# Graph convolution: the last projections in banks that the mixing does not use, and the last batch in two halves

**Trace summary.** How to read it: one execution, slowest core, us unless ns; L and a number is a source line. 1 busy time by engine, 2 the same in 40 slices (tenths; PEclk the granted TensorE clock), 3 DMA queues, 4 the chain that set the end, 5 groups by cost and what they waited for, 6 DMA issues and landing times.

```text
span 371.5 us, 11068 instructions
## 1 busy us (share of the span) xinstructions
PE 350.3 (94%) x3254; PEld 233.4 (63%) x3254; DVE 244.4 (66%) x698; ACT 238.9 (64%) x402; POOL 214.7 (58%) x205
## 2 busy tenths in 40 slices
PE   2389999999999999999998999999999999999996
PEld 0368888787888888899996444444444444444442
DVE  4888888888888856799856545455554545555442
ACT  1998999898989893488889444444344443444430
POOL 0689999999999998210303535444443444434430
PEclk9999999999999999999999999999999999999999
DMA  7353343344333114000000365566655576656722
GB/s 231 124 163 116 123 159 113 113 116 153 126 113 113 57 38 189 2 2 4 2 4 2 113 223 184 197 188 226 217 183 195 195 226 204 193 190 203 226 113 113
DMA packets 26450, 50.64 MB, mean 136 GB/s; under 512 B 1728, under 2 KB 1856, under 8 KB 26432
## 3 DMA queue, kind: packets, MB, share of 16 engines
q1 hardware_dynamic: 26432, 50.40, 41.4%
HBM read 33.62 MB, written 16.78 MB: 136 GB/s over the span
## 4 chain that ended last, share of the span: by engine, by line
PE 91%; ACT 3%; DMA 2%; DVE 2%; issue 1%; SPq 0%; ACTq 0%; DVEq 0%
PE gram L1006 11%; PE gram L1008 11%; PE gram L1007 11%; PE gram L909 10%; PE bank L873 8%; PE gram L916 6%; PE gram L914 6%; PE cross L911 4%; PE own_bank L1008 4%; PE own_bank L1006 4%; PE own_bank L1007 4%; DMA x_ring<-in_x_dram 2%; PE bank L937 2%; PE bank L938 2%; PE bank L939 2%; PE small L892 2%
## 5 line engine op out<-in xcount | busy, mean ns | idle before, releaser
L335 POOL TENSOR_TENSOR parts<-wide,parts 128x512 f32 x64 | 74.0, 1159 | 101.7 <-ACT parts L413 101.7
L413 ACT ACTIVATE parts<-wide 128x512 f32 (+1 forms) x64 | 40.4, 634 | 85.4 <-DVE wide L823 85.4
L315 POOL TENSOR_TENSOR parts<-wide,parts 128x512 f32 (+1 forms) x64 | 75.4, 1182 | 4.1 <-ACT parts L376 4.1
L834 DVE SCALAR_TENSOR_TENSOR h_ring<-gram,out_scale,x_ring 128x512 f32<-128x512 f32 x48 | 36.0, 751 | 63.4 <-PE gram L1008 63.4
L909 PE MATMUL gram<-parts 128*128 (+4 forms) x256 | 76.5, 300 | 0.0
L310 POOL TENSOR_TENSOR squares_lo<-squares 128x512 f16<-128x512 f32 x64 | 68.0, 1062 | 11.2 <-ACT squares L370 11.2
L1006 PE MATMUL gram<-an_hi,parts 128*128 128x512 f16 x192 | 72.8, 379 | 1.5 <-ACT parts L409 1.5
L1008 PE MATMUL gram<-an_lo,parts 128*128 128x512 f16 x192 | 72.8, 379 | 0.0
L1007 PE MATMUL gram<-an_hi,parts 128*128 128x512 f16 x192 | 72.8, 379 | 0.0
L911 PE MATMUL cross<-parts 128*128 (+1 forms) x256 | 56.1, 219 | 0.0
L362 ACT ACTIVATE h_ring<-x_ring,shift,inv 128x512 f32<-128x512 f32 x64 | 51.2, 799 | 3.7 <-DVE shift L553 3.7
(11 more groups left out here) (149 smaller groups left out, 683.9 us busy)
## 6 DMA issues: line engine op xcount, KB each, us to landing
x_ring<-in_x_dram SPq DMA_DIRECT2D x63, 512.0 KB, 3.9
out_dram<-h_ring SPq DMA_DIRECT2D x31, 512.0 KB, 3.0
x_ring<-in_x_dram SPq DMA_DIRECT2D x2, 256.0 KB, 2.7
out_dram<-h_ring SPq DMA_DIRECT2D x2, 256.0 KB, 2.1
w<-in_adj_dram SPq DMA_DIRECT2D x1, 64.0 KB, 6.1
bias_t<-in_L_gnn_bias_dram SPq DMA_DIRECT2D x1, 0.5 KB, 6.4
```

Source lines behind the costliest of these rows:

```text
L315: nc.gpsimd.tensor_tensor(parts[:, b, 1, :], wide[:, k], parts[:, b, 0, :], ALU.subtract).then_inc(lo_ready, 1)
L335: nc.gpsimd.tensor_tensor(parts[:, b, 1, :], wide[:, k], parts[:, b, 0, :], ALU.subtract).then_inc(xw_lo, 1)
```

**Starting point.**

| what | before |
| --- | --- |
| profiled execution: its own time / span | 373.27 / 371.5 us |
| busy: TensorE, VectorE, ScalarE, GpSimd | 350.3, 244.4, 238.9, 214.7 us |
| TensorE clock granted | full in every slice |
| mixing, 202.20 to 368.20 us: TensorE busy, matmuls | 165.92 us, 768 |
| store of 256 KB, from issue to landing | 2.1 us |

**Task.**

```python
# x (64, 128, 512) float32: batch, length, nodes; adj (128, 128) is used as the weight; bias (128,)
h = jnp.maximum(_layernorm(x, axis=-1), 0.0)
xn = jnp.transpose(h, (2, 0, 1))                       # nodes, batch, length
x_norm = xn / jnp.maximum(jnp.linalg.norm(xn, axis=-1, keepdims=True), 1e-12)
mean_sim = jnp.einsum('nbl,mbl->nm', x_norm, x_norm) / B
# keep the int(0.3 * 512) most similar other nodes of each row, zero elsewhere
A = jnp.where(mask, mean_sim, 0)
deg = A.sum(axis=0)
dinv = jnp.where(deg > 0, jax.lax.rsqrt(deg), 0)
An = dinv[:, None] * A * dinv[None, :]
xw = jnp.einsum('nbl,lo->nbo', xn, weight)             # projection
out = jnp.einsum('sd,sbl->dbl', An, xw) + bias         # mixing
return x + jnp.transpose(out, (1, 2, 0))
```

**Patch.** The projections from batch 4 on turn through the same four banks in another order, so that batches 60 and 61 lie in `gram[0]` and `gram[2]` and batches 62 and 63 in `bank[0]` and `bank[1]`. The mixing waits for 62 copies, and for all 64 only ahead of the last batch. ScalarE's first four upper halves go ahead of copies 60 to 63; before, two went ahead of copies 62 and 63 and two followed. The last batch is mixed by 24 matmuls of 256 columns into `own_bank` and `bank[0]`, added in two instructions and stored in two transfers of 128 KB; the last four mixings stand outside the loop.

```diff
-    COPIED_STD, COPIED_DEG, COPIED_AN, COPIED_HI = 5, 45, 52, 62
+    COPIED_STD, COPIED_DEG, COPIED_AN, COPIED_HI = 5, 45, 52, 60
...
+        last_bank, halves = (own_bank, bank[0]), (slice(0, N // 2), slice(N // 2, N))
...
-            return bank[b % 2] if b < 4 else (bank[0], bank[1], gram[0], gram[2])[b % 4]
+            return bank[b % 2] if b < 4 else (gram[0], gram[2], bank[0], bank[1])[b % 4]
...
-            for j in range(G):
+            for j in range(G - 1):
                 sp.wait_ge(last_added, j + 1)
                 sp.dma_start(out[B - G + j], h_ring[:, NS - 1, j]).then_inc(stored[NS - 1], 16)
+            for h in range(2):
+                sp.wait_ge(last_added, G + h)
+                sp.dma_start(out[B - 1][:, halves[h]], h_ring[:, NS - 1, G - 1, halves[h]]).then_inc(stored[NS - 1], 16)
...
-            for b in range(B - COPIED_HI, AHEAD):
-                xw_hi_part(b, b % 4)
...
-                scale_and_add(b, b, last_added if b >= B - G else added)
+                if b < B - 1:
+                    scale_and_add(b, b, last_added if b >= B - G else added)
+            for h in range(2):
+                dve.wait_ge(mixed, B + h)
+                nc.vector.scalar_tensor_tensor(out=h_ring[:, NS - 1, G - 1, halves[h]], in0=last_bank[h][:, halves[h]],
+                                               scalar=out_scale[:], in1=x_ring[:, NS - 1, G - 1, halves[h]],
+                                               op0=ALU.mult, op1=ALU.add).then_inc(last_added, 1)
...
             def project(b):
-                if b >= 8:
+                if b >= 6:
                     pe.wait_ge(xw_kept, b - 3)
-                elif 2 <= b < 6:
+                elif 2 <= b < 4:
                     pe.wait_ge(xw_kept, b - 1)
...
-            def mix(b, i):
-                to = mix_bank[i % MIX_BANKS]
+            def mix(b, i, to=None, part=slice(0, N)):
+                if to is None:
+                    to = mix_bank[i % MIX_BANKS]
...
-                    nc.tensor.matmul(to[:], parts[:, b, 0, cols], an_hi[:, c], start=c == 0, stop=False)
-                    nc.tensor.matmul(to[:], parts[:, b, 1, cols], an_hi[:, c], start=False, stop=False)
-                    last = nc.tensor.matmul(to[:], parts[:, b, 0, cols], an_lo[:, c], start=False, stop=c == NC - 1)
+                    nc.tensor.matmul(to[:, part], parts[:, b, 0, cols], an_hi[:, c, part], start=c == 0, stop=False)
+                    nc.tensor.matmul(to[:, part], parts[:, b, 1, cols], an_hi[:, c, part], start=False, stop=False)
+                    last = nc.tensor.matmul(to[:, part], parts[:, b, 0, cols], an_lo[:, c, part], start=False,
+                                            stop=c == NC - 1)
...
-            pe.wait_ge(xw_kept, B)
+            pe.wait_ge(xw_kept, B - 2)
...
-            with pe.Fori(1, B // 4) as p:
+            with pe.Fori(1, B // 4 - 1) as p:
                 for i in range(4, 8):
                     mix(p * 4 + (i - 4), i)
+            for b in range(B - 4, B - 1):
+                mix(b, b)
+            pe.wait_ge(xw_kept, B)
+            mix(B - 1, B - 1, last_bank[0], halves[0])
+            mix(B - 1, B - 1, last_bank[1], halves[1])
```

More of the change, by code:

```diff
@@ L283, in _ @@
                 store(NG - NS + slot, slot)
-            for j in range(G):
+            for j in range(G - 1):
                 sp.wait_ge(last_added, j + 1)
                 sp.dma_start(out[B - G + j], h_ring[:, NS - 1, j]).then_inc(stored[NS - 1], 16)
+            for h in range(2):
+                sp.wait_ge(last_added, G + h)
+                sp.dma_start(out[B - 1][:, halves[h]], h_ring[:, NS - 1, G - 1, halves[h]]).then_inc(stored[NS - 1], 16)
             for slot in range(NS - 1):
                 sp.wait_ge(stored[slot], 16 * (NG // NS))
-            sp.wait_ge(stored[NS - 1], 16 * (NG // NS - 1 + G))
+            sp.wait_ge(stored[NS - 1], 16 * (NG // NS - 1 + G + 1))
         @block.gpsimd
```

**Effect.** Run time stayed within half a per cent, down by 0.4%.

The changed kernel takes 372.50 us (median of 22 runs, 371.23 to 373.81) against 374.11 us before (22 runs, 372.24 to 375.49). The ratio is 0.996, with a 95% interval of 0.9947 to 0.9973: about 1.5 us, 0.4%. The difference of the medians is 1.6 us.

What follows compares the result with a forecast made beforehand. TensorE was taken to bound the kernel where the change acts, with one 1.5 us wait before the mixing. Start 1.0, last addition 0.3 and store landing 0.2 sum to 1.5 us off 374.1: 372.6 us, between 371.2 and 374.2.

Steps and rivals of the forecast that it cites:

- The start: Start of the mixing: copy 61 takes copy 62's place on ScalarE, ends near 201.1 us; mixing begins about 1.0 us earlier.
- The first lower half: GpSimd ahead of the mixing: first upper half moves to about 199.0 us, so GpSimd's 1.13 us ends before copy 61.
- The last addition: End of the kernel: in halves, the addition that counts takes some 0.43 us in place of 0.75, saving 0.3 us.
- The landing of the last store: End of the kernel: half the data saves perhaps 0.2 us of the 2.1 us landing; the rest looks fixed.
- The matmuls of 256 columns: Last batch's mixing: twenty-four matmuls of 256 columns cost what twelve of 512 do, to within 0.1 us.
- The way to the other side: Last four mixings and last store: code-fetch stall, exposed weight loads, store landing no sooner; some 2 us back, 374.7 us.
- other two risks: End of the kernel: 256-column matmuls expose their weight loads; smaller packets of the last store land no sooner.
- The sum: Whole kernel: 1.0 + 0.3 + 0.2 = 1.5 us off 374.1, 0.4%.

**Why the prediction was right.**

The forecast was 372.6 us, from 374.1, as the sum of 1.0 us where the mixing begins, 0.3 us in the last addition and 0.2 us in the landing of the last store. The measured time is 372.50 us, ratio 0.996 (0.9947 to 0.9973).

**The main cause** is the start of the mixing, which moved 0.97 us forward against the scaling of the matrix; some 0.6 us more come from the end of the program. Counted from the start of the last two `an_lo` instructions, which cuts off a shift at the start of the program that has nothing to do with the change, six traces (of the kernels before and after, and of four kernels with a part of the change) give:

| kernel | to the mixing, us | mixing to end of span, us | sum, us | against before |
| --- | --- | --- | --- | --- |
| before | 6.27 | 169.28 | 175.55 | |
| after | 5.30 | 168.69 | 173.99 | -1.56 |
| new banks, early upper halves, last batch whole | 5.30 | 169.22 | 174.52 | -1.03 |
| last batch in halves, start as before | 6.26 | 168.67 | 174.93 | -0.62 |
| new banks, upper halves and end as before | 6.19 | 169.28 | 175.47 | -0.08 |
| early upper halves, banks and end as before | 7.30 | 169.29 | 176.59 | +1.04 |

The two parts add up: 1.03 + 0.62 = 1.65, against 1.56 together. The runs agree with this only roughly: with the new start alone the kernel took 373.20 us (ratio 0.9983, 0.9962 to 1.0003), with the new end alone 373.04 us (0.9977, 0.9957 to 0.9998). Each interval is 1.5 us wide, so it is the traces that show the start to weigh more than the end.

**The start: right, in mechanism and size.** It was said that copy 61, the copy of batch 61's projection, takes the place of copy 62 in ScalarE's row, behind two upper halves, and that the mixing then begins about 1.0 us earlier. ScalarE's row was just that: from the first of the upper halves on, its starts lie 0.5 us apart, in every kernel, and in the kernel after the mixing follows the end of copy 61 by 0.1 us. Two inputs must be there for the first mixing, the copies that free its banks and the first lower half. With the new banks and the upper halves left where they were, the copies were done by 202.50 but the lower half only at about 204.35, and the time hardly moved (373.73 us, ratio 0.9994, 0.9975 to 1.0013). With the early upper halves and the old banks, the lower half was early but the last copy late, and the kernel became slower (375.71 us, 1.005, 1.0027 to 1.0073). Neither half of the edit gains by itself; together they gain 0.97 us.

**The first lower half: right, by a small margin.** It was said to end before copy 61. It ended at about 201.95, and the copy at 202.11. An idle time of 0.48 us is left between the last projection and the mixing. The copy ends it, but with the copy out of the way the lower half would hold it all the same, and only some 0.16 us would come back (202.11 - 201.95). The prediction said that GpSimd makes an upper half in under 1.2 us; what GpSimd makes is the lower half, in 1.13 us.

**The last addition: about right.** It was put at 0.43 us for half the columns and took 0.48; the saving is 0.27 us (0.75 - 0.48) in place of 0.3.

**The landing of the last store: mis-sized.** It was put at 0.2 us saved, with the remark that the rest looked fixed. The landing fell from 2.1 to 1.7 us, 0.4; by the spans, from the end of the last addition on, 0.34 us. In all six traces this last stretch is 2.51 to 2.58 us with a whole last store and 2.20 to 2.23 us with half of one. Halving the data gave back more than the forecast allowed. The trace of before held a nearer price (DMA view of its last 12 us; KB each, us to landing):

```profile
out_dram<-h_ring SPq DMA_DIRECT2D x1, 512.0 KB, 2.8
out_dram<-h_ring SPq DMA_DIRECT2D x2, 256.0 KB, 2.1
```

That is 0.7 us for 256 KB, an estimate of 0.35 us for 128 KB. The Trainium skill (DMA: Bandwidth & Descriptors, Anatomy of one DMA — SWDGE (gpsimd) path) fits a transfer as about 2.0 us fixed plus its bytes at 436 GB/s: that is an estimate of 0.30 us for the 128 KB saved, near what was measured. But its fixed part is for another issuing engine, and with it 128 KB would land after an estimated 2.3 us, where the trace has 1.7; the measurement decides.

**The matmuls of 256 columns: right.** They were to cost the same to within 0.1 us. In the trace the 24 starts run from 365.37 to 367.88, 0.109 us apart (2.51 / 23), so 2.62 us in all, against 2.59 for twelve of 512 columns (the 768 of before start from 202.22 to 367.76 us, 0.2158 us apart). Their weight loads, 0.10 us each in the trace, stay hidden. The Trainium skill (TensorE: Matmul & The Clock Gate, Back-to-back issue gap) gives N / 2.4 + 2.5 ns for the spacing of isolated matmuls at full clock, an estimate of 109 ns for 256 columns; the trace agrees. For a stream in which every matmul has its own weight load, as here, the same section of the Trainium skill gives about 131 ns at 512 columns; the trace has 215.8, and the measurement decides.

**The way to the other side did not come about.** It had the last four mixings stall on new code outside the loop. In the trace of the kernel after, TensorE has no wait between 202.21 us and the last matmul, and the last addition begins at 368.19 us, where it began at 368.18 before with the same start of the mixing. Its other two risks, bare weight loads and a last store that lands no sooner, didn't come either, as the rows above show.

**The sum** came out close in part by luck. By the traces it is 0.97 + 0.27 + 0.34, less 0.03 for the narrower matmuls, 1.55 us: the 0.14 us that the store gave beyond its term made up for the 0.09 us by which the others fell short.

**What to carry to other kernels.**

Where a stage waits for two chains that share an engine, look for the second chain before freeing the first: here the copies alone were worth 0.08 us, the reordering alone cost 1.04 us, and both together gained 0.97. Two profiles whose spans differ by less than the start of the program varies are compared from a common point behind that start. The name that a trace gives to a wait on several semaphores is to be held against what the program waits for.

**What was not expected.**

- The start of the program varies by more than the change is worth. In the six traces (before, after, and four kernels with a part of the change) the statistics of batch 2, which wait for the first 512 KB load, begin at 6.80 to 8.68 us, and the last two `an_lo` at 195.58 to 198.33 us, in the same order kernel by kernel. The profiled execution with the latest load took 375.69 us, the one with the earliest 371.95. That the load's arrival sets most of a run's distance from the median was not tested by itself.
- A store's landing from issue fell by 0.4 us when it went from 256 to 128 KB, though its rows became 1 KB long in place of 2 KB.
- A VectorE addition out of PSUM took 0.48 us for 256 columns and 0.75 for 512: 0.27 us more for 256 columns more, so an estimate of some 0.21 us that doesn't depend on the columns, if the rest grows evenly with them.
